# 64 experts: the rows of the last three experts are summed on TensorE, and the row load waits for 61 scatters

## What was changed

The rows of experts 61, 62 and 63 (`LATE0 = 3`) are no longer scattered. In the expert loop GpSimd gathers the gates of their rows, VectorE builds for each a matrix `place0[n]` of 128 rows x 512 tokens, with the row's gate at its token and 0 elsewhere, and TensorE multiplies it with `yb` into two banks that hold the sums of all four token tiles (`late_sum`); `combine` adds to the same banks. Those rows of `y0` stay zero. The row load waits for 61 scatters. The eight matmuls of `keep_clock` ahead of the sums are gone, the order of VectorE's work behind the experts is changed, `wt_ready` is given in the expert loop, and one load buffer lies elsewhere.

```diff
@@ -41,6 +41,8 @@
 WIDE = T * K0 + P
 GU_RING = 3
 SHARED_EARLY = 2
+LATE0 = 3
+SENT0 = E0 - LATE0
 
 ZQK = 128
 L1_SCALE = D ** -0.5
@@ -121,6 +123,7 @@
     rows1 = nc.dram_tensor("rows1", (T, D), F32).ap()
     y0 = nc.dram_tensor("y0", (T * K0, D), F32).ap()
     y1 = nc.dram_tensor("y1", (T * K1, D), F32).ap()
+    gates0 = nc.dram_tensor("gates0", (T * K0,), F32).ap()
     listed = nc.dram_tensor("listed", (WIDE,), F32).ap()
     bias_rows = nc.dram_tensor("bias_rows", (P, 2 * P), F32).ap()
 
@@ -226,6 +229,12 @@
         one_chunk = at(4608, NT * K0 * CHUNKS // 2).bitcast(BF16).rearrange("p (i k c) -> p i k c", i=NT, k=K0)
         low_high = at(5120, NT * K0 * CHUNKS).bitcast(BF16).rearrange("p (i k n c) -> p i k n c", i=NT, k=K0, n=2)
         xg = at(2048, XG, D)
+        token_row = sb("token_row", [P, T])
+        place0 = [sb("place0_a", [P, T])[:, :], at(6144, T), at(6656, T)]
+        no_rows = sb("no_rows", [P, P], BF16)
+        late_gate0 = sb("late_gate0", [P, LATE0])
+        late_tok0 = sb("late_tok0", [P, LATE0], I32)
+        late_tok0_f = sb("late_tok0_f", [P, LATE0])
@@ -237,7 +246,7 @@
 
         sil = at(7168, GU_RING, 2 * P)
 
-        acc_in = [at(0, K0, D), wall[:, 6 * W1:6 * W1 + K0 * D].rearrange("p (k d) -> p k d", k=K0), at(2048, K0, D), at(4096, K0, D)]
+        acc_in = [at(0, K0, D), wall[:, 10 * SLOT:10 * SLOT + K0 * D].rearrange("p (k d) -> p k d", k=K0), at(2048, K0, D), at(4096, K0, D)]
 
 
         z = at(2048, NT, P)
@@ -343,10 +352,8 @@
 
 
         BY_VECTOR, BY_TENSOR = (0, 1, 4, 5), (2, 3, 6, 7)
-        adds = [(0, 0), (0, 1), (0, 4), (0, 5)]
-        for i in range(1, NT):
-            adds += [(i, 0), (i, 1), (i - 1, K0), (i, 4), (i, 5)]
-        adds += [(NT - 1, K0)]
+        adds = [(i, k) for i in range(3) for k in BY_VECTOR] + [(0, K0), (1, K0)] + [(3, k) for k in BY_VECTOR] + [(2, K0), (3, K0)]
+
 
         finals = [(i + m, k) for i in range(0, NT, 2) for k in range(K1) for m in range(2)]
 
@@ -402,7 +409,7 @@
             for e in range(E0):
                 load_expert(e)
             for u in range(YB):
-                sp.wait_ge(y_out[u], 16 * ((E0 - u + YB - 1) // YB))
+                sp.wait_ge(y_out[u], 16 * ((SENT0 - u + YB - 1) // YB))
 
             for i in range(NT):
                 if i == 3:
@@ -466,8 +473,15 @@
             for c in range(XG, CHUNKS):
                 gather(c)
                 scatter(c - XG)
-            for e in range(CHUNKS - XG, E0):
+            for e in range(CHUNKS - XG, SENT0):
                 scatter(e)
+                if e == 40:
+                    pool_e.wait_ge(rows0_out, 16 * 2)
+                if 40 <= e < 40 + LATE0:
+                    n = e - 40
+                    pool_e.indirect_dma_start(late_gate0[:, n:n + 1], None, gates0.unsqueeze(1),
+                                              bass.IndirectOffsetOnAxis(row0[:, SENT0 + n:SENT0 + n + 1], 0),
+                                              bounds_check=T * K0 - 1, oob_is_err=False).then_inc(late_in, 16)
 
             w1_rows, w2_rows = (w.rearrange("e p f -> (e p) f") for w in (w1, w2))
 
@@ -611,9 +625,12 @@
             act.dma_start(listed[0:T * K0].rearrange("(c s) -> c s", c=CHUNKS), listed_T).then_inc(listed_out, 16)
             for n in range(SHARED_EARLY, TURNS):
                 silu(n)
-
-
-            act.wait_ge(wt_ready, 1)
+                if n == turn_of(34):
+                    act.wait_ge(wt_ready, 1)
+                    act.wait_ge(rows0_out, 16)
+                    act.dma_start(gates0.rearrange("(i p k) -> p i k", p=P, k=K0), wt8[:, :, :]).then_inc(rows0_out, 16)
+
+
             for i in range(NT):
                 for n, k in enumerate(BY_TENSOR):
                     nc.scalar.activation(diag(i, n), ident, ACT.Copy, scale=wt8[:, i, k:k + 1]).then_inc(diag_ready, 1)
@@ -846,6 +863,21 @@
                     pe.wait_ge(y_sb, e - 1)
                 down_of(4 + n % 2, n % GU_RING, ring_dn[e % SLOTS]).then_inc(y_mm, 1)
 
+            def sum_bank(i):
+                return ps[6 + i // 2][:, (i % 2) * D:(i % 2 + 1) * D]
+
+            def clear_sums():
+                for b in (6, 7):
+                    nc.tensor.matmul(ps[b][:, :].rearrange("p (a b) -> p a b", a=4), no_rows[:, :], spread(counts[:, 0:P], 1, 4),
+                                     start=True, stop=False)
+
+            def late_sum(e):
+                n = e - SENT0
+                pe.wait_ge(one_ready, 1 + NT + n + 1)
+                pe.wait_ge(y_sb, e + 1)
+                for i in range(NT):
+                    nc.tensor.matmul(sum_bank(i), place0[n][:, tile(i)], yb[:, e % YB, :], start=False, stop=False)
+
             pe.wait_ge(slots_ready, 1)
             pe.wait_ge(first_ready, 2)
             turn_x(0)
@@ -863,11 +895,15 @@
                     pe.wait_ge(window_ready, 1)
                     nc.tensor.transpose(ps[3][:, 0:E0], window, con[0:E0, C_IDENT:C_IDENT + E0]).then_inc(window_mm, 1)
             down_mm(E0 - 2)
+            clear_sums()
+            late_sum(E0 - 3)
             down_mm(E0 - 1)
+            late_sum(E0 - 2)
 
 
             for i in range(SHARED_EARLY, NT):
                 shared(FIRST_LATE + i - SHARED_EARLY, i)
+            late_sum(E0 - 1)
             for n in range(FIRST_LATE, TURNS):
                 shared_down(n)
 
@@ -896,13 +932,10 @@
                     pe.wait_ge(diag_ready, len(BY_TENSOR) * i + 2 * half + 2)
                     pe.wait_ge((take_half_in, take_in)[half][i], 16)
                     for n in range(2 * half, 2 * half + 2):
-                        ins = nc.tensor.matmul(ps[4 + i][:, 0:D], diag(i, n), acc_in[i][:, BY_TENSOR[n], :],
-                                               start=(n == 0), stop=(n == len(BY_TENSOR) - 1))
+                        ins = nc.tensor.matmul(sum_bank(i), diag(i, n), acc_in[i][:, BY_TENSOR[n], :],
+                                               start=False, stop=(i % 2 == 1 and n == len(BY_TENSOR) - 1))
                 ins.then_inc(comb_mm, 1)
 
-            keep_clock(7)
-            keep_clock(7)
-            pe.wait_ge(s_res, NT)
             for i in range(NT):
                 combine(i)
             for i in range(NT):
@@ -1010,6 +1043,8 @@
 
             V = nc.vector
             V.memset(zeros, 0.0).then_inc(zero_set, 1)
+            V.memset(late_gate0[:, :], 0.0)
+            V.memset(no_rows[:, :], 0.0)
             V.memset(rel_sb[BUCKETS:BUCKETS + 1, :], 1.0).then_inc(zero_set, 1)
 
             def stats_of(i, src):
@@ -1244,14 +1279,22 @@
                     V.tensor_copy(row0[:, :], ps[3][:, 0:E0]).then_inc(rows_to_ready, 1)
                 if 8 <= e < 8 + WEIGHT_PARTS * NT:
                     weights(*divmod(e - 8, WEIGHT_PARTS))
+                if e == 8 + WEIGHT_PARTS * NT:
+                    dve.sem_inc(wt_ready, 1)
+                    for i in range(NT):
+                        ins = V.tensor_scalar(token_row[:, tile(i)], con[:, C_ROW128:C_ROW128 + P], float(i * P), None, ALU.add)
+                    link(ins)
+                if e == 10 + WEIGHT_PARTS * NT:
+                    dve.wait_ge(rows_to_ready, 1)
+                    link(V.tensor_scalar(late_tok0[:, :], row0[:, SENT0:E0], 3, None, ALU.logical_shift_right))
+                    link(V.tensor_copy(late_tok0_f[:, :], late_tok0[:, :]))
+                if 52 <= e < 52 + LATE0:
+                    n = e - 52
+                    dve.wait_ge(late_in, 16 * (8 + LATE0))
+                    V.tensor_scalar(place0[n], token_row[:, :], late_tok0_f[:, n:n + 1], late_gate0[:, n:n + 1],
+                                    ALU.is_equal, ALU.mult).then_inc(one_ready, 1)
             copy_y(E0 - 2)
             copy_y(E0 - 1)
-            dve.sem_inc(wt_ready, 1)
-            for n in range(FIRST_LATE, TURNS):
-                hidden(n)
-            for i in range(SHARED_EARLY, NT):
-                shared_sum(FIRST_LATE + i - SHARED_EARLY, i)
-            dve.wait_ge(s_res, NT)
             dve.wait_ge(late_in, 16 * 8)
             dve.wait_ge(bias_out, 16 * 2)
 
@@ -1267,21 +1310,34 @@
                 weighted(i, BY_VECTOR[2 * half + 1])
 
             def combined(i):
-                dve.wait_ge(comb_mm, i + 1)
+                dve.wait_ge(comb_mm, 2 * (i // 2) + 2)
                 dve.wait_ge(h2_ready, added(i, BY_VECTOR[-1]))
-                V.tensor_tensor(h[:, i, :], ps[4 + i][:, 0:D], h[:, i, :], ALU.add).then_inc(h2_ready, 1)
+                V.tensor_tensor(h[:, i, :], ps[6 + i // 2][:, (i % 2) * D:(i % 2 + 1) * D], h[:, i, :], ALU.add).then_inc(h2_ready, 1)
 
             half_weighted(0, 0)
             half_weighted(0, 1)
-            for i in range(1, NT):
-                half_weighted(i, 0)
-                combined(i - 1)
-                half_weighted(i, 1)
-                dve.wait_ge(h2_ready, added(i - 1, K0))
-                stats_of(i - 1, h[:, i - 1, :])
-            combined(NT - 1)
-            dve.wait_ge(h2_ready, added(NT - 1, K0))
```

(23 more changed lines are left out.)

## The computation

```python
probs = softmax(x @ router_w.T)                    # 512 x 64
topk_w, topk_ids = top_k(probs, 8); topk_w /= sum(topk_w)
# expert e, on the rows of its tokens (at most 128):
h = silu(xb @ w_gate[e]) * (xb @ w_up[e])          # F = 192
y = h @ w_down[e]                                  # 128 x 256
routed[token] = sum over its 8 experts of topk_w * y[slot]
shared = (silu(x @ wg) * (x @ wu)) @ ws_down
out = h_in + routed + shared                       # 512 x 256
```

## Baseline

| | |
|---|---|
| median of 3 runs | 440.18 us (438.96 to 440.19) |
| profiled execution | 438.42 us, span 436.6 us |
| TensorE busy | 381.9 us, 87% |
| VectorE / ScalarE / GpSimd busy | 209.2 / 163.1 / 170.2 us |
| DMA | 97.69 MB, mean 224 GB/s |

### Profiler output for the unedited kernel

One profiled execution on the slowest core, in us unless ns is written; L12 is line 12 of the kernel. 1 busy time (PEld: TensorE's weight loads), 2 busy tenths in 40 slices (PEclk: granted clock), 3 DMA queues, 4 the chain that ended last, 5 costly groups with the idle time before them and its releaser, 6 DMA issues.

```text
span 436.6 us, 7606 instructions
## 1 busy us (share of the span) xinstructions
PE 381.9 (87%) x2372; PEld 332.0 (76%) x2372; DVE 209.2 (48%) x621; ACT 163.1 (37%) x555; POOL 170.2 (39%) x173
## 2 busy tenths in 40 slices
PE   8399988589999999999999967774699999999980
PEld 7258875469989889999999835643499999999970
DVE  1976985945677885444444438566011111010103
ACT  1159993533232233333333341622053232324220
POOL 4230000067777775444444400000766464644110
PEclk9599998869999999999999998855599999999996
DMA  7999992027999999999701184001799999998404
GB/s 239 372 326 271 266 264 79 1 59 223 306 299 292 289 307 304 294 295 307 210 30 34 36 317 163 2 1 48 245 359 420 392 342 295 338 324 297 158 0 145
DMA packets 45924, 97.69 MB, mean 224 GB/s; under 512 B 8980, under 2 KB 28403, under 8 KB 41918
## 3 DMA queue, kind: packets, MB, share of 16 engines
q1 hardware_dynamic: 32802, 50.68, 39.4%
q0 software_dynamic: 10736, 43.49, 28.9%
q10 hardware_dynamic: 2348, 3.05, 2.0%
HBM read 86.01 MB, written 16.27 MB: 234 GB/s over the span
## 4 chain that ended last, share of the span: by engine, by line
PE 76%; DVE 10%; DMA 6%; issue 3%; ACT 3%; POOL 1%; SPq 0%; DVEq 0%; POOLq 0%
PE bank L759 20%; PE bank L976 13%; PE bank L765 12%; PE bank L986 12%; PE bank L730 6%; DMA wall<-y 2%; PE bank L694 2%; PE bank L665 2%; PE bank L828 2%; PE bank L899 1%; PE bank L676 1%; DVE pool L1156 1%; DMA wall<-rows,tok 1%; PE bank L713 1%; ACT bank L568 1%
## 5 line engine op out<-in xcount | busy, mean ns | idle before, releaser
L759 PE MATMUL bank<-xTs_all,wall 128*128 (+1 forms) x768 | 97.1, 276 | 0.8 <-issue 0.7
L759 PEld LDWEIGHTS bank<-xTs_all,wall 128*128 128x128 f32 x768 | 93.6, 192 | 4.4 <-issue 2.7
L450 POOL DMA_INDIRECT y<-yb,row x64 | 64.5, 1007 | 52.1 <-DVE yb L1211 44.4
L765 PE MATMUL bank<-wall,hid 128*128 128x256 f32 x256 | 65.7, 380 | 0.4 <-DVE yb L1211 0.4
L445 POOL DMA_INDIRECT pool<-rows,tok x32 | 32.7, 1022 | 73.4 <-DVE tok L1180 63.9
L652 ACT ACTIVATE pool<-bank,b1j 128x128 f32<-128x128 f32 x120 | 34.2, 369 | 66.1 <-PE bank L976 66.1
L976 PE MATMUL bank<-pool,wall 128*128 128x128 f32 x480 | 58.0, 281 | 1.0 <-DVE pool L1397 1.0
L976 PEld LDWEIGHTS bank<-pool,wall 128*128 128x128 f32 x480 | 56.6, 197 | 1.6 <-issue 1.6
L590 ACT ACTIVATE pool<-bank 64x128 f32<-64x128 f32 x68 | 18.3, 269 | 105.1 <-PE bank L759 105.1
L986 PE MATMUL bank<-wall,pool 128*128 128x256 f32 x240 | 54.1, 379 | 0.0
L1410 DVE SCALAR_TENSOR_TENSOR pool<-bank,pool 128x256 f32<-128x256 f32 x15 | 6.4, 424 | 90.3 <-PE bank L986 90.3
(11 more groups left out here) (217 smaller groups left out, 466.2 us busy)
## 6 DMA issues: line engine op xcount, KB each, us to landing
wall<-gate_up SPq DMA_DIRECT2D x64, 384.0 KB
wall<-down SPq DMA_DIRECT2D x64, 96.0 KB
y<-pool SPq DMA_DIRECT2D x1, 4096.0 KB
wall<-down SPq DMA_DIRECT2D x64, 64.0 KB
pool<-y SPq DMA_DIRECT2D x6, 512.0 KB, 10.7
wall<-down SPq DMA_DIRECT2D x64, 32.0 KB
rows<-a ACTq DMA_DIRECT2D x2, 512.0 KB, 2.9
y<-yb,row POOLq DMA_INDIRECT x64, 6.4
```

The lines of the kernel that those rows point to most:

```text
L450: pool_e.indirect_dma_start(y0, bass.IndirectOffsetOnAxis(row0[:, e:e + 1], 0), yb[:, e % YB, :], None, bounds_check=T * K0 - 1, oob_is_er ...
L759: ins = nc.tensor.matmul(ps[bank][:, tile(m)], gu[:, lo:lo + P], xT[k], start=(k == 0), stop=(k == KD - 1))
L765: ins = nc.tensor.matmul(ps[bank][:, 0:D], hid[:, u, tile(k)], dn[:, k * D:(k + 1) * D], start=(k == 0), stop=(k == 1))
```

## Forecast, written ahead of the run

TensorE bounds the kernel to about 245 us, then the chain of last scatter, row loads and sums. VectorE ends at 263.2 instead of 269.4, 6.2 us; less a possible b2 delay, 5.6 us gained: 434.6 us, range 432.2 to 437.2.

## On the chip

New time over old: 0.9914, so faster.

The changed kernel took 435.4 us (median of 6 runs, 434.22 to 437.19) beside 439.8 us for the kernel before (6 runs, 438.96 to 440.22): a ratio of 0.9914, 95% interval 0.9891 to 0.9938, or 2.7 to 4.8 us less. The profiled execution took 435.56 us with a span of 433.3 us (before: 438.42 and 436.6). TensorE is busy for 381.9 us, as before, VectorE for 212.5 us instead of 209.2.

What follows compares the result with a forecast made beforehand.

Steps and rivals of the forecast that it cites:

- earlier row load: Behind the experts: loads wait for expert 60's scatter, go out at 246.4, 4.8 us earlier; first rows about 250.4.
- late matmuls: On TensorE behind the experts: twelve added matmuls of 128x256, about 3.1 us, placed where VectorE waits for rows anyway.
- b2 load: Second layer's 1 MB load moves behind the shared sums, near 256, so tile 1's rows no longer wait for it.
- one-hot matrices: In the expert loop: building products of 128x512 falls into VectorE's gaps, as TensorE bounds that loop.
- VectorE's work behind the first rows: VectorE's tail: tile 0 done 252.6, shared products 253.8, then 8.6 and 0.8 us, ending 263.2, not 269.4.
- The rival of the prediction: Without warm-up matmuls, TensorE's clock halves from 252, costing 6 to 7 us, about 441.5 us; held unlikely, slower 0.07.

## Looking back

### Why the prediction was right, and which terms were mis-sized

In what follows, the stretch is the time from VectorE's copy of expert 61's result to the next layer norm; b2 is data of the second layer, whose load of 1 MB went out among the row loads before the change and goes out behind the shared sums now.

**The main cause of the gain is the earlier row load.** With the changed kernel's order of work, and the late matmuls left out in both, the kernel took 440.6 us when the load waited for all 64 scatters and 434.9 us when it waited for 61: 5.7 us for three scatters less. The load went out 6.25 us behind the copy of expert 61's result in the one and 1.31 us behind it in the other, so 4.94 us earlier. The prediction had taken 4.8 us from the starts of the two scatters and got first rows at 250.4; they came at 250.73, in a record whose expert loop stood 0.52 us later. This step held. All the rest of the change but the late matmuls (new order, moved b2 load, dropped warm-up, one-hot matrices), with the rows late, cost 1.1 us (440.6 beside 439.5 us), so the change is that loss and the 5.7 us. None of the parts of that loss but the b2 load was tried alone.

**The time was forecast as 434.6 us and measured as 435.4 us**, with the range of 432.2 to 437.2 around it. The ratio of 0.9914 makes the gain 3.8 us, against the 5.6 us forecast. The direction was right, and the forecast gain about one and a half times the measured one.

**The term that failed is VectorE's work behind the first rows.** The prediction had VectorE work from its first rows to the last statistics for 12.8 us without a pause. It measured 14.34 us (250.73 to 265.07). Of the 1.5 us by which that was too short, 0.74 us are a wait for the second late shared product and 0.35 us a wait for TensorE's combine. Some half a microsecond is left, and most of it would be the new order of the sums: four sums of one tile in a row take 2.12 us, each adding to what the one before wrote, where the old kernel set another tile's addition or the statistics between each two sums and came to the next at 0.92 us a pair, 1.84 for four. That last part is read from the traces and wasn't tried alone.

**The late matmuls were priced at 3.1 us and take 5.4.** The prediction took a row of four 128x256 matmuls at 1.03 us; but the kernel issues two there, and each is recorded twice, so twelve are 24 records and take 5.37 us in the chain of the changed kernel. (By the same count the dropped warm-up was four matmuls, which the trace records as eight.) The prediction also had them run only where VectorE waits for rows anyway, which was half true. TensorE is in one piece up to 260.18, and the late sums push back the copy of the last expert, ahead of which VectorE waits 2.68 us instead of 0.95, and the late shared expert. With the late matmuls left out the wait of 0.74 us was gone, so it is theirs; the 0.35 us can't be laid to them by that run, as the combine kept VectorE waiting longer there (1.74 us). For with the twelve matmuls left out the stretch from the copy of expert 61 to the layer norm was 1.33 us longer, 22.05 instead of 20.72 us, because TensorE then paused for 3.60 us, the granted clock fell to 0.51, and the four shared down matmuls took 3.78 us instead of 1.89. In the whole time the two can't be told apart (434.9 and 435.4 us, intervals 0.9875 to 0.9943 and 0.9891 to 0.9938).

**The one-hot matrices were to fall into VectorE's gaps, and they did.** Their three products of 128x512 take 0.55 us each from 221.67 on, and the expert loop kept its 2.20 us from one expert to the next.

**The rival of the prediction, a clock at half rate once the warm-up matmuls are gone, is a real mechanism that did not strike where it was feared.** The prediction's rival had the clock fall to half from 252 on and cost 6 to 7 us. Its condition, an idle TensorE, is not given there in the changed kernel: the clock is 1.00 from 246 to 265. It is given with the late matmuls left out, where TensorE paused for 3.60 us and ran at 0.51 from 251 to 256, or with them left out and all 64 experts scattered, where it idled for 8.55 us and ran at 0.50 from 256 to 261. In the stage behind the layer norm a part of it did come: TensorE ran at 0.50 from 266 to 272, where the kernel before had a mean of 0.72 from 270 to 276, yet the attention took only 0.29 us more. Keeping the warm-up matmuls in the changed kernel was not tried. The Trainium skill, "TensorE: Matmul & The Clock Gate", section "Part 1: The HAM clock gate (the "warmup" mystery)", has an idle array at 1.2 GHz and a busy one at 2.4 GHz; with 0.50 behind the idle stretch and 1.00 in the unbroken one, as shares of 2.4 GHz, the trace agrees.

**The b2 load was rightly named, but not priced by itself.** The prediction let tile 1's rows come free of it, and its sum dropped the whole pause of 3.46 us ahead of them. In the old kernel, holding this one load back until the first row sum of tile 2 took 3.2 us off (436.3 us, ratio 0.9914, no worse than the whole change): the wait ahead of tile 1 fell from 3.46 to 1.00 us. So nearly as large a gain was to be had without the late sums. In the changed kernel, putting it back among the rows cost 2.70 us in the stretch, 1.34 of which is a table load that the edit brought onto the path, so 1.36 us are b2's. The parts don't add up to a sum: both the early load and the moved b2 work on the same wait ahead of tile 1. What the early load would give in the old kernel, without the late sums, wasn't tried.

**The new order of VectorE's work shows as a condition, not as a gain of its own.** With shared products and shared sums put ahead of all row sums again, the changed kernel took 438.4 us, 3 us more, as VectorE took its first row at 257.05 instead of 250.73. Part of that is the place of the late sums on TensorE, ahead of the late shared expert: its first product came 7.54 us behind the copy of expert 61's result, and 3.91 us in the kernel before. With the whole change but for the late matmuls, and the rows late, the kernel took 440.6 us, 1.1 us more than before the change, so these parts together give nothing without early rows.

**The rest lies outside the stretch.** In the profiled executions the stretch gave 4.83 us and the span 3.3. 0.52 us are the later expert loop ahead of it, 0.29 the attention of the second layer (20.87 us between the two layer norms, 20.58 before), 0.72 what comes after. Such shifts are in every run (19.33 to 20.87 us between the layer norms over eight kernels that do the same work there), with other mean clocks: the two shortest, 19.33 and 19.85 us, had 0.89 and 0.91, the kernel before 0.71 and the changed one 0.75. What sets the clock in that stage was not tried.

### What to carry to other kernels

When a stage reads back what the last one scattered, count from the last scatter's start to the first load, and let the last few results reach the sum another way: three scatters less brought the loads forward by 4.9 us. Give the consumer work in an order that takes the rows as they land; the same early loads with VectorE's old order kept less than a third of the gain, with the added matmuls ahead of the work that VectorE then waited for. Before that, look for a transfer nobody needs yet among the ones on the path: holding back a single 1 MB load by one wait gave 3.2 us, with no other change. And before matmuls are taken off TensorE in such a tail, look at what they do to its clock.

### What the runs showed of the hardware that was not expected

- Work added to TensorE made the tail shorter, in one profiled execution of each kernel. Twelve matmuls of 128x256 (5.37 us in the chain) kept the granted clock at 1.00, where without them it was 0.51 from 251 to 256, and the four matmuls behind them took 1.89 instead of 3.78 us. The tail was 1.33 us shorter with them; the whole kernels can't be told apart (434.9 us without, 435.4 us with them).
- Eight loads of 512 KB took a median of 7.4 to 7.5 us from issue to landing when a 1 MB load of another engine's queue was held back (six kernels), and 10.0 to 10.1 us with it among them (two kernels).
- When a DMA issue was taken out of its place in ScalarE's program, the table load that had stood behind it moved: from idle time to the path of the layer norm, 1.34 us more of waiting for a load of 1.28 us. The Trainium skill, "ScalarE: Activation LUTs", section "What ACT_TABLE_LOAD costs", puts the load at about 1283 ns; the trace agrees with 1.28 us.
